# A decoder layer: the second normalisation's scaling on VectorE, and four smaller moves in the instruction order

## The chip, the cores and the metric

One NeuronCore of a Trainium2 chip runs the kernel. The time is the device time of one execution in microseconds (us); lower is better. TensorE (PE) multiplies matrices into PSUM banks, VectorE (DVE), ScalarE (ACT) and GpSimd (POOL) work on rows, and the queue of SyncE (SP) issues the DMAs. Each engine runs its own instruction list in order; semaphores tie the lists together. VectorE, ScalarE and GpSimd are written by hand here in their exact order, so moving a call moves everything behind it on that engine.

## The reference

A pre-norm decoder layer on x of 8 batches x 112 tokens x 512 features, in fp32:

```python
x = x + attn(layernorm(x))              # window mask: all queries of a batch get one row (see below)
x = x + xattn(layernorm(x), ctx)        # 16 heads of 32, 257 image keys and 118 text keys, two softmaxes
x = x + ffn(layernorm(x))               # 8 experts, gate/up/down of 512x512, golden-ratio routing weights
```

With 112 tokens every pair is masked out in the first attention, so its output is the mean of the values of the batch. The cross attention projects queries, image keys and values, text keys and values, applies an RMS norm to queries and keys over all 512 features, and adds the outputs of the two softmaxes before the output projection Wo.

## The kernel before

**Precision.** A matmul of two fp32 operands is made of three faster passes: each operand is split into a rounded "hi" part (ScalarE, `hi`) and the remainder "lo" (VectorE or GpSimd, `lo`), and `mm3` (L316 to L320) issues hi*hi, hi*lo and lo*hi.

**Units and the ring.** The dense work of the first half of the kernel is cut into units (`UNITS`, L67 to L85): `k0..k3` of a batch are its four blocks of keys, `v0..v2` its values, `s` the sums of the squared keys (for the RMS norm), `vl` the last image key's values of all batches, `q` the queries, `pv` a step's probabilities times values, `o` a 128-token tile of the output projection, `t2` the transpose of a normalised tile, `lg` the router logits. A unit writes one of two PSUM banks, in turn by its number in `UNITS`. TensorE may begin unit u only when the reader of unit u-2 has read its bank:

```python
def begin(unit):
    u = AT[unit]
    if u >= 2:
        pe.wait_ge(fill_out[u % 2], u // 2)
    return RING[u % 2]
```

The readers are ScalarE for keys, values and queries, and VectorE for `s` (`key_mean`, L1286), for `pv` (`diagonal`, L1431), for `o` (`x2_add`, L1442) and, as the last of two readers, for `t2` (`xt_rest`, `t_parts`).

**Opening.** Batches 0 and 1 have their keys and values projected and the first residual is added (`x1_add`, `ln1_sums`, `x1_norm`), its tiles are transposed (`transpose_x1`), and the queries follow. GpSimd sums the squared keys of a batch (`key_squares`, L1790); unit `s` multiplies those sums by ones.

**Attention loop.** There are N = 32 steps: step n is batch b = n // 4, head group g = n % 4 of four heads. In step n TensorE runs `pv(n-1)`, two of the three transposes of the probabilities of step n (`turn(n, 0)`, `turn(n, 1)`), the scores of step n+2, the first dense unit of `STEPS[n]`, `turn(n, 2)` and the second dense unit (L736 to L757). VectorE (`attend`, L1495) starts a step with `reciprocals(n + 1)`, then adds the residual of the output tile, takes the row maxima of step n+2 and copies `turn(n, 2)`; GpSimd scales the probabilities of step n+1 (`normalise`, L1841); ScalarE (`attend`, L1055) copies the two transposes (`turned`), computes the exponentials of the four heads of step n+2 (`exps`) and copies dense units out.

**The last batch and a half.** From step 24 (m = n - 24) the dense units are no longer keys and values but the output projection of tile m (`o`), and from step 26 the transpose of tile m-2 (`t2`). The second layer norm sits between the two: VectorE adds the tile to X (`x2_add`), takes mean and variance (`x2_sums`), ScalarE takes the root (`x2_root`), VectorE refines it (`x2_rstd`), and ScalarE scales the tile (`x2_norm`, L1019) for TensorE's transpose and ScalarE's and VectorE's splits. Wo is split in four pieces (`wo_split` on ScalarE, `wo_rest` on VectorE, steps 22 and 23). `add_bias` (L1818) on GpSimd adds the output bias to a tile of X in the steps that `BIAS_STEPS` names.

**Experts.** After the loop the experts run, from about 320 us to the end, the first with plain products and the others with seven block products for each of gate and up.

Of the kernel before, what the change touches and what calls it, by code (L numbers as in the profile page):

```python
# [9 lines left out]
ALU = mybir.AluOpType  # L10
# [3 lines left out]
P = 128  # L14
# [5 lines left out]
N = B * G  # L20
# [44 lines left out]

RING = (6, 7)
UNITS = [("kt", t, c) for t in range(2) for c in range(C)]  # L67
UNITS += [(u, 0) for u in ("k0", "k1", "k2", "k3", "v0", "v1", "s", "v2")] + [("vl",)]
UNITS += [(f"k{c}", 1) for c in range(C)] + [("q", 0, c) for c in range(C)]
UNITS += [("v0", 1), ("s", 1), ("qs", 0)] + [("q", 1, c) for c in range(C)] + [("v1", 1), ("v2", 1)]  # L70

QSTEP = 8

BIAS_STEPS = (2, 6, 10, 11, 14, 15, 18)

STEPS = [((u, b), (v, b)) for b in range(2, B - 1) for u, v in (("k0", "k1"), ("v0", "k2"), ("v1", "k3"), ("v2", "s"))]
STEPS += [((u, B - 1), (v, B - 1)) for u, v in (("k0", "k1"), ("k2", "k3"), ("v0", "s"), ("v1", "v2"))]
# [31 lines left out]
def decoder(nc, x, ctxT, ctx_txt, ctx_last, wkv, wo_attn, bo4, wkT, wkiT, wvT, wviT, wqT, woT, ob, cols,  # L109
            wg, wu, wd, wr, out):  # L110
    with ExitStack() as ctx:
# [14 lines left out]
        def sem(name):  # L126
            return ctx.enter_context(nc.semaphore(name))
# [17 lines left out]
        mcorr = at("mcorr", 2240, [P, 1])  # L145
        means = at("means", 2496, [P, D])
        nmax, psums, prec = (at(n, 4544 + 128 * i, [S, G, R, 2]) for i, n in enumerate(("nmax", "psums", "prec")))
        nmr = at("nmr", 4928, [P, NT])
        tril = at("tril", 5056, [P, E, E])
        vlast = at("vlast", 5312, [B, D])  # L150

# [100 lines left out]
        def operands(t, s, u):  # L252
# [42 lines left out]
        score_mm, max_done, exp_done, rec_done, norm_done, turn_mm, pt01_done, pt2_done = (  # L295
            sem(n) for n in ("score_mm", "max_done", "exp_done", "rec_done", "norm_done", "turn_mm", "pt01_done",
                             "pt2_done"))
        wo_hi_done, wo_lo_done, ot_hi_done, ot_lo_done, ln2_var, ln2_root, ln2_done, xn2_done = (
            sem(n) for n in ("wo_hi_done", "wo_lo_done", "ot_hi_done", "ot_lo_done", "ln2_var", "ln2_root",
                             "ln2_done", "xn2_done"))  # L300
        xt_hi_done, wr_zero, wr_hi_done, wr_lo_done, router_act, router_dve = (
            sem(n) for n in ("xt_hi_done", "wr_zero", "wr_hi_done", "wr_lo_done",
                             "router_act", "router_dve"))
# [135 lines left out]
        def _(pe):  # L439
# [117 lines left out]
            for j in range(4, NT):  # L557
                broadcast(j)
            values(0, 1)
            square_sums(0)  # L560
            values(0, 2)
            last_values()


# [171 lines left out]
            for n in range(N):  # L736
                if n:
                    pv(n - 1)
                turn(n, 0)
                turn(n, 1)  # L740
                if n + 2 < N:
                    scores(n + 2)
                if n == QSTEP:
                    query_sums(1)
                if n == N - 2:

                    first_product(0, 0, 0, False)
                if n >= 4 * (B - 2) + 2:

                    turn(n, 2)  # L750
                    dense(STEPS[n][0])
                else:
                    dense(STEPS[n][0])
                    turn(n, 2)
                dense(STEPS[n][1])
                if n == N - 2:
                    first_product(0, 0, 1, False)  # L757
# [89 lines left out]
        def _(act):  # L847
# [168 lines left out]
                act.wait_ge(ln2_var, b + 1)  # L1016
                root(lnr0[:, b:b + 1], lnx[:, b:b + 1]).then_inc(ln2_root, 1)

            def x2_norm(b):  # L1019
                act.wait_ge(ln2_done, b + 1)  # L1020
                if b >= 2:
                    act.wait_ge(fill_mm, AT["t2", b - 2] + 1)
                act.activation(xn2[b % 2][:], X[:, b, :], ACT.Identity, bias=nmr[:, b:b + 1],
                               scale=rstd[:, b:b + 1]).then_inc(xn2_done, 1)

            def xt_out(b):
                u = ("t2", b)
                act.wait_ge(fill_mm, AT[u] + 1)
# [26 lines left out]
            def attend(n):  # L1055
                b, g = divmod(n, G)
                m = n - 4 * (B - 2)
                turned(n, 0)
                turned(n, 1)
                if g == 0 and b and b < B - 1:  # L1060
                    key_root(b + 1)
                if n == QSTEP + 2:
                    query_root(1)
                if 0 <= m < NT - 2:
                    split_o(m + 1)
                if m == NT - 1:
                    x2_root(m - 1)
                if m >= 2:

                    xt_out(m - 2)  # L1070
                if m == NT - 1:
                    x2_norm(m - 1)
                first = STEPS[n][0] if m < 2 else None
                if n + 2 < N:
                    exps(n + 2, 0, 1)
                dense_out(first)
                if n + 2 < N:
                    exps(n + 2, 1, 2)
                if n + 2 < N:
                    exps(n + 2, 2, 3 if m >= 1 else 4)  # L1080
                if m == 6:
                    split_e(0, 1, 2, C)
                if 1 <= m < NT - 1:
                    x2_root(m - 1)
                    if n + 2 < N:
                        exps(n + 2, 3, 4)

                dense_out(STEPS[n][1])
                if 1 <= m < NT - 1:
                    x2_norm(m - 1)  # L1090
                if g == 1 and b + 3 < B:
                    ctx_split(b + 3)
                if n == N - 10:
                    wo_split(0)
                    wo_split(1)
                elif n == N - 9:
                    split_o(0)
                    wo_split(2)
                    wo_split(3)
                elif n == N - 7:  # L1100
                    act.wait_ge(wr_zero, 2)
                    act.wait_ge(d_wr, 16)
                    hi(wr_hi[:, :, 0:E], wr_raw[:, :, :]).then_inc(wr_hi_done, 1)
                elif n == N - 6 or n == N - 5:
                    split_e(0, 0, n - N + 6, n - N + 7)
                elif n == N - 4:
                    split_e(0, 0, 2, C)
                elif n == N - 3:
                    split_e(0, 1, 0, 2)
# [34 lines left out]

            split_o(NT - 1)
            x2_root(NT - 1)
            x2_norm(NT - 1)
            silus(0, 0, 0)
            silus(0, 0, 1)
            logits_out(0)  # L1150
# [79 lines left out]
        def _(dve):  # L1230
# [150 lines left out]
            x1_norm(0)  # L1381
            x1_norm(1)
            ctx_rest(1)
            key_mean(0)
            ln1_sums(1)
            for i in range(2):
                dve.wait_ge(wq_hi_done, i + 1)
                lo(wq_lo[i][:], wq_raw[i][:], wq_hi[i][:]).then_inc(wq_lo_done, 1)
            xt1_rest(0)
            x1_norm(2)  # L1390
            xt1_rest(1)
# [57 lines left out]
                ln_sums((b,))  # L1449
                dve.tensor_scalar(lnx[:, b:b + 1], mv[:, b, 1:2], LN_EPS, None, ALU.add).then_inc(ln2_var, 1)  # L1450

            def x2_rstd(b):
                s = slice(b, b + 1)
                dve.wait_ge(ln2_root, b + 1)
                refine(rstd[:, s], lnr0[:, s], lna[:, s], lnx[:, s]).then_inc(dve_own, 1)
                dve.wait_ge(dve_own, own.next())
                dve.scalar_tensor_tensor(nmr[:, s], mv[:, b, 0:1], -1.0, rstd[:, s], ALU.mult, ALU.mult).then_inc(ln2_done, 1)

            def xt_rest(b):
                u = ("t2", b)  # L1460
# [34 lines left out]
            def attend(n):  # L1495
# [17 lines left out]
                if m >= 5:  # L1513
                    if m < NT:
                        x2_sums(m - 1)
                    if m == NT - 1:
                        x2_rstd(m - 1)
                    turned(n)
                    t_parts(m - 2)
                else:  # L1520
                    turned(n)
                    if m >= 1:
                        x2_sums(m - 1)
# [6 lines left out]
                if b and b < B - 1:  # L1530
                    if g == 0:
                        key_refine(b + 1)
                    elif g == 1:
                        key_norm(b + 1, 0)
                        if m == 1:
                            x2_rstd(0)
                        key_norm(b + 1, 1)
                    elif g > 1:
                        key_norm(b + 1, g)
                if 2 <= m < NT - 1:  # L1540
                    x2_rstd(m - 1)
                if g == 2 and b + 3 < B:
                    ctx_rest(b + 3)
                if n == QSTEP + 2:
# [147 lines left out]
                t_rests(j)  # L1692
            x2_add(NT - 1)
            x2_sums(NT - 1)
            x2_rstd(NT - 1)
            product(0, 0, 0)
            product(0, 0, 1)
            t_parts(NT - 1)
# [312 lines left out]
```

## Time and profile before

| | |
|---|---|
| median of 3 runs | 764.56 us (763.76 to 764.69) |
| profiled execution | 764.23 us, its span 762.4 us, granted TensorE clock 1.00 |
| busy in the span | PE 740.3 us (97%), weight loads 625.1, DVE 497.7 (65%), ACT 382.4 (50%), POOL 495.8 (65%) |
| TensorE's idle time | 22.1 us, of which 8.6 at the start |
| longest chain | PE 80% of the span, DVE 10%, POOL 5% |

A timeline row gives the start of a group of like instructions from the start of the span, the length of the group, engine, line, operation, output and inputs, and in brackets the engine's idle time ahead of it with what ended that. Two starts on one engine subtracted give the time that passed there. The next instruction of VectorE or ScalarE starts some 0.1 us before the written end of the one before it.

### The profile page before, as it was taken

The numbers are of one execution on the slowest core, as the hardware profiler recorded it, in microseconds if no ns is written. First come the engines' busy times: TensorE is split into PE (matmuls) and PEld (weight loads), VectorE is DVE, ScalarE is ACT, GpSimd is POOL, SyncE is SP. The second block draws the span as 40 slices with busy tenths as digits, with TensorE's granted clock in tenths as the row PEclk, the third lists the DMA queues.
The fourth block names the chain that finished last, engine by engine and source line by source line (L and its number), as shares of the span: only waits on it lengthen the run. The fifth ranks groups of instructions, "written<-read, shape, count | busy, mean of one in ns | idle before, by whom it ended". The sixth has DMA issues, their size and how long they took to land.

```text
span 762.4 us, 12382 instructions
## 1 busy us (share of the span) xinstructions
PE 740.3 (97%) x4605; PEld 625.1 (82%) x4605; DVE 497.7 (65%) x837; ACT 382.4 (50%) x955; POOL 495.8 (65%) x407
## 2 busy tenths in 40 slices
PE   5999999999999998999999999999999999999998
PEld 4879787777777766889899898898898898898986
DVE  5578666779787798758646548449358367466473
ACT  4633678788787789645244333234133333334220
POOL 2854258788887676629397948947758668659500
PEclk9999999999999999999999999999999999999999
DMA  8621011011010111250012031021111111120102
GB/s 338 257 74 43 1 42 43 2 43 43 2 44 1 58 56 57 74 189 1 1 72 94 1 111 55 24 88 55 56 56 56 55 56 57 56 80 30 56 1 96
DMA packets 21434, 48.12 MB, mean 63 GB/s; under 512 B 1920, under 2 KB 3456, under 8 KB 20864
## 3 DMA queue, kind: packets, MB, share of 16 engines
q1 hardware_dynamic: 21376, 47.34, 17.6%
q8 instruction: 37, 0.61, 0.3%
q14 instruction: 21, 0.17, 0.1%
HBM read 43.65 MB, written 1.84 MB: 60 GB/s over the span
## 4 chain that ended last, share of the span: by engine, by line
PE 80%; DVE 10%; POOL 5%; issue 3%; ACT 2%; DMA 1%; SPq 0%; DVEq 0%; ACTq 0%; POOLq 0%
PE ps L318 24%; PE ps L319 23%; PE ps L320 23%; PE ps L635 3%; POOL prob L1846 3%; PE ps L618 2%; DVE tmp L1618 2%; DVE blk L1623 2%; PE ps L651 2%; DVE h_lo L1234 1%; DVE nmax L1418 1%; DVE u L1618 1%; DMA txt_raw<-in_ctx_txt 1%; ACT prob L993 1%; POOL ksq L1779 1%
## 5 line engine op out<-in xcount | busy, mean ns | idle before, releaser
L1846 POOL TENSOR_TENSOR prob<-prob,prec 112x1028 f32<-112x1028 f32 x64 | 91.7, 1455 | 35.6 <-DVE prec L1423 34.8
L993 ACT ACTIVATE prob<-ps,nmax 112x257 f32<-112x257 f32 (+1 forms) x256 | 103.2, 426 | 15.2 <-DVE nmax L1418 15.2
L1948 POOL TENSOR_TENSOR w_res<-w_raw,w_hi 128x512 fp32r<-128x512 f32 x56 | 89.8, 1614 | 29.6 <-ACT w_hi L852 29.0
L1634 DVE SCALAR_TENSOR_TENSOR acc<-ps,wtok,acc 128x512 f32<-128x512 f32 x56 | 41.7, 748 | 72.8 <-PE ps L320 72.7
L318 PE MATMUL ps<-ed_hi,h_hi 128*128 128x512 f32 x224 | 88.0, 393 | 1.1 <-DVE h_lo L1234 0.9
L319 PE MATMUL ps<-ed_lo,h_hi 128*128 128x512 f32 x224 | 87.3, 390 | 0.0
L320 PE MATMUL ps<-ed_hi,h_lo 128*128 128x512 f32 x224 | 87.3, 390 | 0.0
L319 PE MATMUL ps<-t_lo,w_hi 128*128 128x448 f32 x224 | 82.0, 366 | 0.0
L318 PE MATMUL ps<-t_hi,w_hi 128*128 128x448 f32 x224 | 81.9, 365 | 0.0
L1857 POOL TENSOR_TENSOR ed_lo<-ed_raw,ed_hi 128x512 fp32r<-128x512 f32 x32 | 41.2, 1317 | 53.7 <-ACT ed_hi L852 53.7
L1418 DVE TENSOR_REDUCE nmax<-ps 112x1 f32<-112x257 f32 (+1 forms) x192 | 65.2, 409 | 11.6 <-PE ps L618 11.4
L1184 ACT ACTIVATE blk<-blk 128x896 f32<-128x896 f32 x28 | 26.7, 954 | 90.7 <-DVE blk L1618 90.7
L852 ACT ACTIVATE h_hi<-blk 128x896 fp32r<-128x896 f32 x28 | 26.8, 958 | 89.8 <-DVE blk L1623 89.8
L1948 POOL TENSOR_TENSOR s_lo<-s_raw,w_hi 128x512 fp32r<-128x512 f32 x42 | 65.7, 1565 | 0.0
L318 PE MATMUL ps<-xt_hi,w_hi 128*128 128x448 f32 x168 | 61.5, 366 | 0.0
L319 PE MATMUL ps<-xt_lo,w_hi 128*128 128x448 f32 x168 | 61.5, 366 | 0.0
L852 ACT ACTIVATE w_hi<-s_raw 128x512 fp32r<-128x512 f32 x42 | 26.1, 620 | 60.8 <-POOL s_raw L1944 60.8
L993 ACT ACTIVATION_READ_ACCUMULATOR prob<-ps,nmax 112x1 f32 x256 | 54.9, 215 | 0.0
L635 PE MATMUL ps<-ident,prob 112*128 112x112 f32 (+1 forms) x384 | 49.4, 264 | 4.9 <-ACT pt L1000 4.0
L635 PEld LDWEIGHTS ps<-ident,prob 112*128 112x128 f32 (+1 forms) x384 | 39.1, 139 | 16.7 <-ACT pt L1000 7.8
L318 PEld LDWEIGHTS ps<-ed_hi,h_hi 128*128 128x128 f32 x224 | 42.0, 188 | 12.5 <-DVE h_lo L1234 3.2
L320 PEld LDWEIGHTS ps<-ed_hi,h_lo 128*128 128x128 f32 x224 | 42.0, 188 | 8.8
(287 smaller groups left out, 2027.7 us busy)
## 6 DMA issues: line engine op xcount, KB each, us to landing
ed_raw<-in_wd SPq DMA_DIRECT2D x8, 1024.0 KB, 5.5
w_raw<-in_wg SPq DMA_DIRECT2D x7, 1024.0 KB, 5.5
w_raw<-in_wu SPq DMA_DIRECT2D x7, 1024.0 KB, 5.6
ctx_raw<-in_ctxT SPq DMA_DIRECT2D x8, 768.0 KB, 4.6
txt_raw<-in_ctx_txt SPq DMA_DIRECT2D x2, 944.0 KB, 6.6
X<-in_x SPq DMA_DIRECT2D x1, 1792.0 KB, 11.9
acc<-X SPq DMA_DIRECT2D x7, 256.0 KB, 4.7
out<-acc SPq DMA_DIRECT2D x7, 256.0 KB, 2.0
```

The costliest lines, as they stand in the source:

```text
L318: pe.matmul(o, wh, xh, start=first, stop=False)
L319: pe.matmul(o, wh, xl, start=False, stop=False)
L320: return pe.matmul(o, wl, xh, start=False, stop=last)
L635: mm = pe.transpose(ps[0:k, 4 + t % 2, r * S:(r + 1) * S], prob[n % G][:, r, t * P:t * P + k], ident[0:S, 0:S])
L852: return act.activation(o, i, ACT.Copy)
L993: act.activation(prob[g][:, r, k0:k1], ps[0:S, r, k0:k1], ACT.Exp, bias=nmax[:, g, r, kind:kind + 1], accum_out=psums[:, g, r, kind:kind + ...
L1184: act.activation(blk[i][:], blk[i][:], ACT.Silu).then_inc(block_silu, 1)
L1418: dve.tensor_reduce(nmax[:, g, r, kind], ps[0:S, r, k0:k1], AX.X, ALU.max, negate=True).then_inc(max_done, 1)
L1634: dve.scalar_tensor_tensor(acc[:, j, :], ps[:, down_bank(e, j), :], wtok[:, j, e:e + 1], acc[:, j, :], ALU.mult, ALU.add).then_inc(acc_don ...
L1846: pool.tensor_tensor(p, p, prec[:, g, :, kind:kind + 1].to_broadcast([S, R, k1 - k0]), ALU.mult)\
L1857: pool.tensor_tensor(lo[:, c0:c1, :], raw[:, c0:c1, :], f(w[:, c0:c1, :]), ALU.subtract)\
L1948: pool.tensor_tensor(results[u][i], sources[u][i], f(w_hi[u][i][:]), ALU.subtract).then_inc(w_lo_done[u], 1)
```

## The change

Six edits in one:

1. Opening. Unit `v2` of batch 0 stands ahead of unit `s` of batch 0, in `UNITS` and in TensorE's order, and VectorE runs `key_mean(0)` behind `ln1_sums(1)` and both `lo` splits of Wq instead of ahead of them.
2. `BIAS_STEPS`: the tile biases of steps 2, 6, 10, 11, 14, 15, 18 are at 2, 6, 10, 14, 15, 18, 19. So step 11 has none any longer and step 19 has one.
3. ScalarE copies the values of a step behind the exponentials of two heads instead of one; copies of keys stay behind one.
4. ScalarE splits all four pieces of Wo in step 22 instead of two in step 22 and two in step 23.
5. The scaling of a tile by the second layer norm is one `tensor_scalar` (subtract, multiply) on VectorE directly behind the refinement, instead of VectorE's product for the bias and ScalarE's activation.
6. From step 26 TensorE runs the dense unit `t2` ahead of `turn(n, 2)`, as in all steps before, and no longer behind it.

```diff
-UNITS += [(u, 0) for u in ("k0", "k1", "k2", "k3", "v0", "v1", "s", "v2")] + [("vl",)]
+UNITS += [(u, 0) for u in ("k0", "k1", "k2", "k3", "v0", "v1", "v2", "s")] + [("vl",)]
-BIAS_STEPS = (2, 6, 10, 11, 14, 15, 18)
+BIAS_STEPS = (2, 6, 10, 14, 15, 18, 19)
@@ TensorE, opening
             values(0, 1)
+            values(0, 2)
             square_sums(0)
-            values(0, 2)
             last_values()
@@ TensorE, step n
-                if n >= 4 * (B - 2) + 2:
-                    turn(n, 2)
-                    dense(STEPS[n][0])
-                else:
-                    dense(STEPS[n][0])
-                    turn(n, 2)
+                dense(STEPS[n][0])
+                turn(n, 2)
                 dense(STEPS[n][1])
@@ ScalarE
-            def x2_norm(b):
-                act.wait_ge(ln2_done, b + 1)
-                if b >= 2:
-                    act.wait_ge(fill_mm, AT["t2", b - 2] + 1)
-                act.activation(xn2[b % 2][:], X[:, b, :], ACT.Identity, bias=nmr[:, b:b + 1],
-                               scale=rstd[:, b:b + 1]).then_inc(xn2_done, 1)
@@ ScalarE, step n (its calls of x2_norm go too)
                 first = STEPS[n][0] if m < 2 else None
+                heads = 1 if first and first[0][0] == "k" else 2
                 if n + 2 < N:
-                    exps(n + 2, 0, 1)
+                    exps(n + 2, 0, heads)
                 dense_out(first)
                 if n + 2 < N:
-                    exps(n + 2, 1, 2)
-                if n + 2 < N:
-                    exps(n + 2, 2, 3 if m >= 1 else 4)
+                    exps(n + 2, heads, 3 if m >= 1 else 4)
@@
                 if n == N - 10:
-                    wo_split(0)
-                    wo_split(1)
+                    for c in range(C):
+                        wo_split(c)
                 elif n == N - 9:
                     split_o(0)
-                    wo_split(2)
-                    wo_split(3)
@@ VectorE, opening
             ctx_rest(1)
-            key_mean(0)
             ln1_sums(1)
             for i in range(2):
                 dve.wait_ge(wq_hi_done, i + 1)
                 lo(wq_lo[i][:], wq_raw[i][:], wq_hi[i][:]).then_inc(wq_lo_done, 1)
+            key_mean(0)
             xt1_rest(0)
@@ VectorE, called where x2_rstd was
-            def x2_rstd(b):
+            def x2_norm(b):
                 s = slice(b, b + 1)
                 dve.wait_ge(ln2_root, b + 1)
                 refine(rstd[:, s], lnr0[:, s], lna[:, s], lnx[:, s]).then_inc(dve_own, 1)
                 dve.wait_ge(dve_own, own.next())
-                dve.scalar_tensor_tensor(nmr[:, s], mv[:, b, 0:1], -1.0, rstd[:, s], ALU.mult, ALU.mult).then_inc(ln2_done, 1)
+                if b >= 2:
+                    dve.wait_ge(fill_mm, AT["t2", b - 2] + 1)
+                dve.tensor_scalar(xn2[b % 2][:], X[:, b, :], mv[:, b, 0:1], rstd[:, s], ALU.subtract, ALU.mult).then_inc(xn2_done, 1)
```

## Rows read from the trace of the kernel before

**Rows 1.** Busy time by stretch, one row a stretch: engines, instructions, granted clock, DMA share.

```profile
260.00:320.00 60.00, 54.43 (x508) 40.73 (x507) 50.22 (x143) 51.10 (x172) 40.10 (x32) 1.00 0.12 37
320.00:740.00 420.00, 419.07 (x1988) 369.43 (x1984) 248.40 (x272) 149.40 (x207) 279.27 (x191) 1.00 0.17 60
```

**Rows 2.** TensorE's waits: line, releaser, total us, times, longest.

```profile
PE ps L635 <- ACT pt L1000: 4.0, 6, 1.2
...
PE ps L318 <- DVE kx L1289: 0.7, 1, 0.7
```

**Rows 3.** Timeline, 52 to 60 us: start, length, engine, line, operation, idle before.

```profile
52.04 0.73 POOL L1799 TENSOR_TENSOR ksum<-ksum,ksq 128x258 f32<-128x258 f32 x1
...
52.87 0.67 PE L490 MATMUL ps<-ksum,ones 128*128 128x258 f32 x2 [0.71 <-issue]
...
55.42 0.54 DVE L1289 TENSOR_SCALAR kx<-ps 128x376 f32<-128x376 f32 x1
...
58.21 2.35 DVE L1234 TENSOR_TENSOR wq_lo<-wq_raw,wq_hi 128x1536 fp32r<-128x1536 f32 x2
...
59.09 0.28 PE L318 MATMUL ps<-ctx_hi,wki_hi 128*128 128x258 f32 x1
```

**Rows 4.** Timeline, 86 and 181 to 198 us: VectorE, GpSimd, VectorE, GpSimd twice, TensorE.

```profile
85.90 0.62 DVE L1319 SCALAR_TENSOR_TENSOR qa<-qa,qr 128x448 f32<-128x448 f32 x1
...
181.71 1.65 POOL L1820 TENSOR_TENSOR X<-X,ob_sb 128x512 f32<-128x512 f32 x1
...
182.26 1.58 DVE L1319 SCALAR_TENSOR_TENSOR qsq<-qsq,KX 128x448 f32<-128x448 f32 x1
...
184.81 2.84 POOL L1846 TENSOR_TENSOR prob<-prob,prec 112x1028 f32<-112x1028 f32 x2 [1.45 <-DVE prec L1423]
...
193.86 3.22 POOL L1846 TENSOR_TENSOR prob<-prob,prec 112x1028 f32<-112x1028 f32 x2
...
197.14 0.99 PE L635 MATMUL ps<-ident,prob 112*128 112x112 f32 x8 [0.41 <-POOL prob L1846]
```

**Rows 5.** Timeline, 236 to 258 us: ScalarE, VectorE, TensorE.

```profile
236.74 0.60 ACT L887 ACTIVATE VR<-ps 128x512 f32<-128x512 f32 x1 [1.33 <-PE ps L320]
...
239.76 0.20 DVE L1423 RECIPROCAL prec<-psums 112x8 f32<-112x8 f32 x1 [1.37 <-ACT prob L993]
...
257.99 0.98 PE L635 MATMUL ps<-ident,prob 112*128 112x112 f32 x8 [0.49 <-POOL prob L1846]
```

**Rows 6.** Timeline, 267 to 270 us: VectorE, TensorE.

```profile
267.63 1.95 DVE L1234 TENSOR_TENSOR wo_lo<-wo_raw,wo_hi 128x512 fp32r<-128x512 f32 x2 [1.95 <-ACT wo_hi L852]
...
269.69 0.47 PE L318 MATMUL ps<-wo_hi,ot_hi 128*128 128x512 f32 x1 [0.48 <-issue]
```

**Rows 7.** Timeline, 275 to 310 us: VectorE five times, ScalarE.

```profile
275.19 0.20 DVE L1423 RECIPROCAL prec<-psums 112x8 f32<-112x8 f32 x1
...
287.94 0.20 DVE L1423 RECIPROCAL prec<-psums 112x8 f32<-112x8 f32 x1
...
298.56 0.69 DVE L1234 TENSOR_TENSOR xt_lo<-ps,xt_hi 128x512 fp32r<-128x512 f32 x1 [0.46 <-ACT xt_hi L852]
...
302.09 0.20 DVE L1423 RECIPROCAL prec<-psums 112x8 f32<-112x8 f32 x1
...
309.53 0.20 DVE L1423 RECIPROCAL prec<-psums 112x8 f32<-112x8 f32 x1
...
295.04 0.81 ACT L1023 ACTIVATE xn<-X,nmr,rstd 128x512 f32<-128x512 f32 x1
```

**Rows 8.** Timeline: VectorE row scalings at 62, 71 us, a refinement at 313, GpSimd beside them.

```profile
62.42 0.54 DVE L1277 TENSOR_SCALAR xn<-X,mv,rstd 128x512 f32<-128x512 f32 x1
...
70.61 1.04 DVE L1277 TENSOR_SCALAR xn<-X,mv,rstd 128x512 f32<-128x512 f32 x1
...
312.70 1.21 DVE L1240 SCALAR_TENSOR_TENSOR lna<-lna,lnx 128x1 f32<-128x1 f32 x1
...
312.61 2.53 POOL L1857 TENSOR_TENSOR eu_lo<-eu_raw,eu_hi 128x512 fp32r<-128x512 f32 x2
```

More of the change, by code:

```diff
@@ L147, in decoder @@
         nmax, psums, prec = (at(n, 4544 + 128 * i, [S, G, R, 2]) for i, n in enumerate(("nmax", "psums", "prec")))
-        nmr = at("nmr", 4928, [P, NT])
         tril = at("tril", 5056, [P, E, E])
@@ L297, in decoder @@
                              "pt2_done"))
-        wo_hi_done, wo_lo_done, ot_hi_done, ot_lo_done, ln2_var, ln2_root, ln2_done, xn2_done = (
-            sem(n) for n in ("wo_hi_done", "wo_lo_done", "ot_hi_done", "ot_lo_done", "ln2_var", "ln2_root",
-                             "ln2_done", "xn2_done"))
+        wo_hi_done, wo_lo_done, ot_hi_done, ot_lo_done, ln2_var, ln2_root, xn2_done = (
+            sem(n) for n in ("wo_hi_done", "wo_lo_done", "ot_hi_done", "ot_lo_done", "ln2_var", "ln2_root", "xn2_done"))
         xt_hi_done, wr_zero, wr_hi_done, wr_lo_done, router_act, router_dve = (
@@ L1070, in attend @@
                     xt_out(m - 2)
-                if m == NT - 1:
-                    x2_norm(m - 1)
                 first = STEPS[n][0] if m < 2 else None
+                heads = 1 if first and first[0][0] == "k" else 2
                 if n + 2 < N:
-                    exps(n + 2, 0, 1)
+                    exps(n + 2, 0, heads)
                 dense_out(first)
                 if n + 2 < N:
-                    exps(n + 2, 1, 2)
-                if n + 2 < N:
-                    exps(n + 2, 2, 3 if m >= 1 else 4)
+                    exps(n + 2, heads, 3 if m >= 1 else 4)
                 if m == 6:
@@ L1088, in attend @@
                 dense_out(STEPS[n][1])
-                if 1 <= m < NT - 1:
-                    x2_norm(m - 1)
                 if g == 1 and b + 3 < B:
@@ L1146, in _ @@
             x2_root(NT - 1)
-            x2_norm(NT - 1)
             silus(0, 0, 0)
@@ L1516, in attend @@
                     if m == NT - 1:
-                        x2_rstd(m - 1)
+                        x2_norm(m - 1)
                     turned(n)
@@ L1535, in attend @@
                         if m == 1:
-                            x2_rstd(0)
+                            x2_norm(0)
                         key_norm(b + 1, 1)
@@ L1540, in attend @@
                 if 2 <= m < NT - 1:
-                    x2_rstd(m - 1)
+                    x2_norm(m - 1)
                 if g == 2 and b + 3 < B:
@@ L1694, in _ @@
             x2_sums(NT - 1)
-            x2_rstd(NT - 1)
+            x2_norm(NT - 1)
             product(0, 0, 0)
```

## The prediction

> **What bounds the kernel.** I read the page's busy list first: TensorE works for 97% of the span, so a change can only win where TensorE stands still or add places where it does. The view by stretches says where: from 320 us on TensorE is busy for 419.07 of 420 us, while from 260 to 320 us it is busy for 54.43 of 60 [rows 1]. TensorE's list of waits names the cause: 4.0 us in six waits for ScalarE's copies of the turned probabilities, against 0.7 us once for VectorE's `key_mean` [rows 2]. Then I followed the timeline at each of the five places that the diff touches and asked which wait ends last there. Nothing in the kernel runs by a clock of its own at these places: the loads are issued well ahead, so a microsecond that TensorE gains or loses before 320 us moves the rest of the kernel as a block. The forecast is therefore a sum over places.
>
> **Edit 1, the opening: a loss of 1.5 us.** TensorE waited for unit `s`, because GpSimd's sum of squares ended at 52.04 + 0.73 = 52.77; it had stood for 0.71 us by the row [rows 3]. With `v2` (about 2.7 us of matmuls) ahead of `s` that wait is covered. But the units share two banks. `s` of batch 0 becomes unit 15, and the first key unit of batch 1 is unit 17: `begin` makes it wait for the eighth read of the odd bank. The odd units before it are four text-key units, two key units, `v1` and `s`, so the eighth read is `key_mean(0)` on VectorE. Before, that unit was gated by ScalarE's copy of `v2`, and `key_mean(0)` ran at 55.42. Now it runs behind `ln1_sums(1)` and the two Wq splits. VectorE has no gap there: `key_mean` began at 55.42, and the last of the moved block ended at 58.21 + 2.35 = 60.56 [rows 3]. The same instructions in another order end at the same time, so the bank comes free at 60.56 and the keys of batch 1 start at about 60.6 in place of 59.09: 60.6 - 59.1 = 1.5 us lost. What follows (transposes, ScalarE's split, VectorE's rest, next transpose) hangs on those units, so nothing takes it up later. Bounds: not under 1.3, as only the small instructions of the block can overlap better, not over 1.8.
>
> **Edit 2, the bias of step 11: a gain of 1.1 us.** GpSimd adds a bias from 181.71 to 183.36. VectorE's last step of the query refinement starts inside that, at 182.26, and takes 1.58 us; the same instruction took 0.62 at 86 us [rows 4]. VectorE is so 0.96 us late for `reciprocals(13)` and for `key_mean(4)`. The second costs TensorE the 0.7 us of [rows 2]; the first releases GpSimd at 184.81, which then has work without a gap up to `normalise(14)`, 193.86 + 3.22 = 197.08, and TensorE stands for 0.41 us until that [rows 4]. So up to 0.7 + 0.4 = 1.1 us come back, and VectorE's 0.96 nearly suffices for both, with edit 3 giving ScalarE's exponentials a few tenths ahead. Bounds 0.7 and 1.2. The biases that slide to steps 14, 15 and 18 meet what the old ones met there.
>
> **Edits 2 and 3 at step 19: a gain of 0.5 us.** ScalarE stood for 1.33 us before it could copy the values at 236.74, with three heads of exponentials still to do; `reciprocals(21)` came at 239.76, after VectorE had waited 1.37 us for them [rows 5]. From copy to reciprocal are 3.0 us, 0.6 for the copy and so 0.8 a head. With a second head ahead of the copy the exponentials end up to 0.8 us earlier. GpSimd starts its chain (scaling, text squares, scaling, key squares, scaling) on that reciprocal and ends it where TensorE waits 0.49 us at 257.99 [rows 5]. The new bias of step 19 runs in GpSimd's gap, but can stretch VectorE's key scaling beside it as in step 11, which leaves some 0.55 of the 0.8 us. That still covers the 0.49. Bounds 0 and 0.5. In the other value steps the copy waits for TensorE longer than a head takes, or for 0.3 us less (step 11, where the copy would end with VectorE's own copy that TensorE awaits); I cost those at nothing, and at 0.1 us each if that cover is gone.
>
> **Edit 4, Wo's splits.** VectorE stood for 1.95 us until ScalarE had split the third piece, and then took 1.95 for two pieces up to 269.58; TensorE's first output projection began at 269.69, 0.48 us of idle ahead of it by the row [rows 6]. With all pieces split in step 22 (ScalarE then does two more of about 0.5 us in a step where TensorE needs nothing from it for over a microsecond) VectorE goes straight through four pieces and is 2.5 us earlier. TensorE wins that wait and the one for ScalarE's copy before it, about 0.9 us in all; VectorE keeps 1.9 us at the reciprocals at 275.19, the rest going into a wait for the scores of step 26 and a collision of the key refinement with GpSimd.
>
> **Edits 5 and 6, steps 25 to 30: from 0.9 to 2.7 us.** ScalarE was what every loop hung on: it scaled a tile for 0.81 us at 295.04 [rows 7] and only then copied the probabilities for which TensorE waited. Taking this off shortens ScalarE's round by 0.7 to 0.8 us, and TensorE's own work would allow as much: its 5.6 idle us of [rows 1] in some seven steps are 0.8 us a step. What is late next is VectorE. Its rounds, reciprocal to reciprocal, were (287.94 - 275.19)/2 = 6.4, then (302.09 - 287.94)/2 = 7.1, then 309.53 - 302.09 = 7.4 us [rows 7]. The first two had no idle time. Each gets a scaling of 0.54 [rows 8] (0.45 with the overlap of neighbours) for a product that cost some 0.1 to 0.2: +0.35, so 6.75. The next two had waits for ScalarE, of which the 0.46 of [rows 7] is one; they lose most of these and get the scaling: 6.7. The last had about a microsecond of such waits: 6.6. VectorE's lead at the reciprocal of 309.53 is then 1.9 - 2 x 0.35 + 2 x 0.4 + 0.8 = 2.8 us. TensorE follows VectorE here, since `t2` of a tile may begin only when `x2_add` of the next has read the bank, and step 31 waits for VectorE's copy behind the last scaling; 0.1 of the lead goes there. So 2.7 us up to 320 us, the 0.9 of edit 4 among them. Edit 6 alone changes the order of 0.4 us pieces; without edit 5 it would win nothing, with it the transposed tile reaches ScalarE without the copy in between. Bounds: 0.9 (VectorE gives everything back) and 5.0 (no VectorE bound, those 5.6 us nearly gone).
>
> **A rule against this edit.** A VectorE scaling of this very form took 0.54 us at 62 us, and 1.04 at 71 us, when GpSimd was squaring queries; a one-column refinement took 1.21 us beside GpSimd's split at 312.61 [rows 8]. The Trainium skill ("SBUF — State Buffer", section "SBUF: two separate sides") says that VectorE and GpSimd share one pair of ports as an exclusive lock, held for a whole instruction, while ScalarE has ports of its own. The trace agrees, with the 1.04 and 1.21 above. By that rule alone the scaling was better off on ScalarE; where it falls into GpSimd's gap, as I place it in steps 25 to 29, it costs nothing extra.
>
> **Sum.** +1.5 - 1.1 - 0.5 - 2.7 = -2.8 us. The profiled execution took 764.23 us, 1.8 more than its span, so 761.4; it lies 0.33 us under the median of the runs, so against that median 764.56 - 2.8 = **761.8 us**.
>
> **Rivals.** A measurement of this kernel can tell about 0.2%, 1.5 us, from no change.
> - *TensorE bounds the last rounds* (13%). For it: ScalarE's wait is the 4.0 us of [rows 2]. Against it: VectorE's rounds without idle time were 6.4 us before anything is added. Then steps 24 to 31 win 5.0: +1.5 - 1.1 - 0.5 - 5.0 = -5.1, 759.5 us.
> - *The middle gives nothing* (14%). The collision of step 11 only moves to another GpSimd instruction, and step 19's bias takes what the exponentials win: +1.5 - 2.7 = -1.2, 763.4 us, no change that can be told.
> - *Slower, the port lock* (18%, of them 8% slower). In steps 26 to 30 GpSimd's gap shrinks with the round, refinement and scaling of each tile meet its splits, and each meeting costs about 1.0 us for a small instruction (1.21 against the 0.20 of a reciprocal of eight columns [rows 7, 8]) or 0.5 for the scaling. From the second microsecond lost in this way (-2.8 + 1.3 = -1.5) the result is within 0.2%; it is slower by over 0.2% from 4.3 us on, about four meetings: 766.1 us and more.
> - The forecast as summed has 55%; its own range is 760.4 to 763.0.
>
> Faster: 55% + 13% = 68%; same: 14% + 10% = 24%; slower 8%. The range 759.5 to 764.3 leaves out the slow end and a little at the fast end.
>
> **What would show it.** Right: keys of batch 1 start at about 60.6 us behind VectorE's `key_mean`, with over a microsecond of TensorE idle; no wait for `kx` at 184; TensorE's waits for `pt` by ScalarE mostly gone, rounds of 6.7 us in steps 26 to 29 with VectorE near full; TensorE busy as before from there on. Wrong: if the opening shows no idle, or if VectorE's refinements beside GpSimd take over a microsecond in several steps.

## The result, and the profile after

The changed kernel took 767.85 us (median of 7 runs, 765.63 to 768.49) against 764.56 (7 runs, 763.76 to 765.93) of the kernel before: ratio 1.0036, interval 1.0023 to 1.0049, so 2.8 us slower by the ratio (3.3 by the medians), where 2.8 us faster was forecast. The profiled execution took 767.85 us, its span 766.4 us, at a granted clock of 0.993 over the whole span.

First TensorE's list of waits (line, releaser, total us, times, longest):

```profile
PE ps L649 <- issue: 3.4, 2, 2.7
PE ps L316 <- DVE kx L1268: 2.1, 1, 2.1
PE ps L666 <- DVE X L1424: 1.8, 3, 0.8
PE ps L649 <- DVE xt_lo L1213: 1.0, 1, 1.0
...
PE ps L633 <- POOL prob L1828: 0.4, 1, 0.4
```

The waits for ScalarE's copies, 4.0 us in [rows 2], are gone, as intended; in their place TensorE stands 1.8 us for VectorE's residual additions (`X`) and 1.0 us for its split (`xt_lo`). Two single waits are longer than any that was there after the start (1.2 us): 2.1 us for `kx` and 2.7 us with no releaser named ("issue"). The view by stretches (length, busy time of PE, weight loads, DVE, ACT, POOL, granted clock, DMA share, GB/s) shows a second thing, which was not in [rows 1]: the clock column.

```profile
260.00:320.00 60.00, 54.41 (x479) 41.42 (x478) 53.49 (x140) 45.28 (x164) 39.58 (x32) 0.97 0.10 36
320.00:740.00 420.00, 418.48 (x1995) 369.28 (x1994) 245.17 (x269) 148.55 (x207) 278.27 (x191) 0.99 0.18 60
315.00:320.00 5.00, 3.31 (x35) 3.02 (x36) 3.14 (x7) 0.79 (x2) 0.46 (x1) 0.62 0.00 0
320.00:325.00 5.00, 4.24 (x35) 3.45 (x34) 3.39 (x10) 1.53 (x3) 0.43 (x1) 0.50 0.41 144
325.00:330.00 5.00, 5.00 (x22) 4.53 (x21) 1.65 (x2) 0.00 (x0) 1.03 (x1) 0.86 1.01 376
```

Around the end of the 2.7 us wait TensorE fell to the lower of its two levels, 1.2 in place of 2.4 GHz, and stayed there for about 10.2 us: by the clock of the last three rows 3.8 us of the first, all 5.0 of the second and 1.4 of the third. The seven executions differ in this: three have a granted clock of 0.993, four one of 0.998, and none 1.0. VectorE's busy time from 260 to 320 us rose from 50.22 to 53.49 us.

To find where time came and went I took the start of each step's `pv` product in both traces and subtracted. The start differs between executions (the first matmul of the profiled ones came at 8.6 to 10.4 us), so only differences between two places of one line count. In these two the first key product came at 35.33 and 35.34 us, so here the shift at pv(0) is the opening's own:

| start of | pv(0) | pv(8) | pv(11) | pv(12) | pv(16) | pv(20) | pv(23) | pv(25) | pv(29) | pv(30) | pv(31) | end |
|---|---|---|---|---|---|---|---|---|---|---|---|---|
| after minus before, us | +1.63 | +1.20 | +1.22 | +0.23 | +0.73 | +0.46 | -0.14 | -1.53 | -1.50 | +0.69 | +2.77 | +4.0 |

Up to step 29 the kernel was 1.5 us ahead, and 3.1 us better than at pv(0). Then 5.5 us were lost, 4.3 of them between pv(29) and pv(31): 2.2 up to pv(30), where the wait is, and 2.1 up to pv(31), at half clock. The timeline there (GpSimd, ScalarE, VectorE, TensorE; start, length, engine, line, idle before):

```profile
310.46 5.00 POOL L1839 TENSOR_TENSOR eu_lo<-eu_raw,eu_hi 128x512 fp32r<-128x512 f32 x4
...
311.68 1.05 ACT L845 ACTIVATE eu_hi<-eu_raw 128x1024 fp32r<-128x1024 f32 x1
...
309.89 0.63 DVE L1217 TENSOR_TENSOR lna<-lnr 128x1 f32<-128x1 f32 x1 [0.50 <-ACT lnr L851]
310.55 1.20 DVE L1219 SCALAR_TENSOR_TENSOR lna<-lna,lnx 128x1 f32<-128x1 f32 x1
311.79 3.68 DVE L1221 SCALAR_TENSOR_TENSOR rstd<-lna,lnr 128x1 f32<-128x1 f32 x1
315.51 0.55 DVE L1439 TENSOR_SCALAR xn<-X,mv,rstd 128x512 f32<-128x512 f32 x1
315.97 0.61 DVE L1408 COPY pt<-ps 120x448 f32<-120x448 f32 x1
...
316.69 1.35 PE L649 MATMUL ps<-pt,VR 128*32 128x112 f32 x24 [2.67 <-issue]
```

The last step of the refinement is an instruction on one column of 128 rows. It took 0.16 us in the steps before; here it took 3.68, and ended when GpSimd's four splits of the expert weights did (310.46 + 5.00 = 315.46). Behind it on VectorE stood the scaling and the third copy of the turned probabilities (315.97), and TensorE's `pv` stood for that copy. Before, the same refinement had met the first two splits, its second and third instruction for 1.21 us each ([rows 8] and the first row below), and then a gap. The lines of the kernel before that say why there was a gap:

```profile
313.94 1.21 DVE L1242 SCALAR_TENSOR_TENSOR rstd<-lna,lnr 128x1 f32<-128x1 f32 x1
...
317.22 2.50 POOL L1857 TENSOR_TENSOR eu_lo<-eu_raw,eu_hi 128x512 fp32r<-128x512 f32 x2 [2.08 <-ACT eu_hi L852]
...
315.38 0.81 ACT L1023 ACTIVATE xn<-X,nmr,rstd 128x512 f32<-128x512 f32 x1 [1.68 <-DVE nmr L1457]
316.10 1.04 ACT L852 ACTIVATE eu_hi<-eu_raw 128x1024 fp32r<-128x1024 f32 x1
```

ScalarE's scaling of the tile waited for VectorE's refinement (1.68 us), and its `eu_hi` split stood behind that scaling in its order. GpSimd's second pair of splits needs `eu_hi`. So the scaling on ScalarE was also a gate: GpSimd could not fill the gap until VectorE had refined. Edit 5 took the gate away. ScalarE split at 311.68, at once, and GpSimd never paused.

The opening, in the order of [rows 3]:

```profile
52.05 0.75 POOL L1781 TENSOR_TENSOR ksum<-ksum,ksq 128x258 f32<-128x258 f32 x1
...
54.71 0.60 PE L488 MATMUL ps<-ksum,ones 128*128 128x258 f32 x2
...
57.78 2.35 DVE L1213 TENSOR_TENSOR wq_lo<-wq_raw,wq_hi 128x1536 fp32r<-128x1536 f32 x2
60.05 0.54 DVE L1268 TENSOR_SCALAR kx<-ps 128x376 f32<-128x376 f32 x1
...
60.64 0.39 PE L316 MATMUL ps<-ctx_hi,wki_hi 128*128 128x258 f32 x1 [2.05 <-DVE kx L1268]
```

The 0.71 us ahead of `s` are gone, `key_mean` ran at 60.05 behind the Wq splits, and the keys of batch 1 began at 60.64 after 2.05 us of idle.

Steps 11 to 15. First the changed kernel, with the rows of [rows 4] and ScalarE's copy of the values, then the one before:

```profile
183.42 0.63 DVE L1298 SCALAR_TENSOR_TENSOR qsq<-qsq,KX 128x448 f32<-128x448 f32 x1
...
194.49 0.60 ACT L880 ACTIVATE VR<-ps 128x512 f32<-128x512 f32 x1 [0.60 <-PE ps L318]
...
196.40 1.77 DVE L1280 SCALAR_TENSOR_TENSOR KR<-KR,col,ka 128x258 f32<-128x258 f32 x1
198.09 0.81 DVE L1282 SCALAR_TENSOR_TENSOR KR<-KX,col,ka 128x118 f32<-128x118 f32 x1
...
194.09 3.22 POOL L1828 TENSOR_TENSOR prob<-prob,prec 112x1028 f32<-112x1028 f32 x2
197.27 0.61 POOL L1780 TENSOR_TENSOR ksq<-KR 128x258 f32<-128x258 f32 x1
...
199.00 0.90 PE L616 MATMUL ps<-KR,QF 32*112 32x376 f32 x8 [0.65 <-issue]
```

```profile
194.27 0.60 ACT L887 ACTIVATE VR<-ps 128x512 f32<-128x512 f32 x1 [1.39 <-PE ps L320]
...
196.17 1.20 DVE L1301 SCALAR_TENSOR_TENSOR KR<-KR,col,ka 128x258 f32<-128x258 f32 x1
197.29 0.33 DVE L1303 SCALAR_TENSOR_TENSOR KR<-KX,col,ka 128x118 f32<-128x118 f32 x1
...
197.71 0.79 POOL L1798 TENSOR_TENSOR ksq<-KR 128x258 f32<-128x258 f32 x1 [0.62 <-ACT KR L876]
```

The query refinement at 183.42 takes 0.63 in place of 1.58 us, worth 1.0 us. But GpSimd's pause of 0.62 us at 197 us is gone too (ScalarE began the copy to `KR` at 196.56, before at 197.12), and VectorE's key scaling beside it takes 1.77 and 0.81 in place of 1.20 and 0.33 us, at which the scores of step 16 start 0.65 us late. It looks like step 30 on a small scale, but no run holds GpSimd back here, so that is argued and not shown. The earlier copy to `KR` comes from edit 3: ScalarE's idle time before the values' copy of that step fell from 1.39 to 0.60 us, and the copy to `KR` came the same 0.8 us earlier in its round.

### The profile page after: what moved, and what is told of

Its sections match the earlier page's. It is cut to its first block, busy times and chain, and to the rows that moved or that the text cites. A ratio compares the mean times of both kernels' runs of the same rounds, so it can differ in the third digit from the quotient of the medians.

```text
span 766.4 us, 12347 instructions
## 1 busy us (share of the span) xinstructions
PE 742.6 (97%) x4605; PEld 628.0 (82%) x4605; DVE 497.6 (65%) x837; ACT 379.0 (49%) x948; POOL 494.6 (65%) x407
## 4 chain that ended last, share of the span: by engine, by line
PE 80%; DVE 13%; POOL 3%; issue 2%; DMA 1%; ACT 0%; SPq 0%; DVEq 0%; POOLq 0%; ACTq 0%
PE ps L316 24%; PE ps L317 23%; PE ps L318 23%; PE ps L633 4%; PE ps L616 3%; PE ps L649 2%; DVE tmp L1600 2%; POOL prob L1828 2%; DVE blk L1605 1%; DVE nmax L1397 1%; DVE stats L1225 1%; DVE h_lo L1213 1%; DVE u L1600 1%; DMA txt_raw<-in_ctx_txt 1%; DVE pt L1408 1%
## 5 line engine op out<-in xcount | busy, mean ns | idle before, releaser
L317 PEld LDWEIGHTS ps<-ed_lo,h_hi 128*128 128x128 f32 x224 | 42.1, 188 | 8.5
```

What stands on the lines that cost most here:

```text
L317: pe.matmul(o, wh, xl, start=False, stop=False)
```

## The experiments

The kernel before ran beside each batch of four, on the same chip; the last four rows ran on another chip than the eight above them. "Ratio" is to the kernel before in the same batch, so ratios compare across batches; at this size 0.001 is 0.76 us. Whole results first:

| kernel | median us (lowest to highest) | ratio [interval] |
|---|---|---|
| the changed kernel | 767.85 (765.63 to 768.49) | 1.0036 [1.0023, 1.0049] |
| edit 1 undone | 764.43 (762.84 to 766.52) | 0.9996 [0.9984, 1.0007] |
| GpSimd waits | 762.47 (761.05 to 763.90) | 0.9967 [0.9955, 0.9979] |
| copy first | 768.76 (767.16 to 770.27) | 1.0052 [1.0037, 1.0067] |
| edit 5 undone | 763.10 (761.09 to 764.37) | 0.9971 [0.9958, 0.9983] |
| GpSimd waits, edit 1 undone | 760.08 (759.87 to 760.65) | 0.9943 [0.9931, 0.9955] |
| GpSimd waits, `key_mean` first | 759.31 (758.74 to 760.42) | 0.9932 [0.9920, 0.9944] |
| before with edit 1 | 766.75 (765.56 to 768.63) | 1.0031 [1.0020, 1.0043] |
| before with edits 2, 3 | 762.83 (761.77 to 763.49) | 0.9974 [0.9965, 0.9983] |
| before with edit 4 | 763.22 (761.99 to 765.07) | 0.9981 [0.9971, 0.9990] |
| before with edit 6 | 763.64 (762.67 to 764.91) | 0.9990 [0.9981, 0.9999] |
| before with edits 4, 6 | 762.58 (761.16 to 763.75) | 0.9974 [0.9961, 0.9986] |
| GpSimd waits, `key_mean` first, edit 5 undone | 759.12 (758.89 to 759.81) | 0.9932 [0.9919, 0.9944] |

**Edit 1 undone.** Units, square sums and `key_mean(0)` as before; all else changed.

```diff
-... "v0", "v1", "v2", "s")]
+... "v0", "v1", "s", "v2")]
-            values(0, 2)
             square_sums(0)
+            values(0, 2)
```

> The changed kernel with edit 1 alone undone (unit s ahead of v2 again, key_mean(0) ahead of the first sums). My theory of the opening: TensorE's keys of batch 1 wait for a bank that VectorE frees 1.6 us later, and nothing takes that up. Then this kernel is 1.6 us faster than the changed one, about 766.2 us, with keys of batch 1 at about 59.1 us and no wait for kx over 1 us; the loss at step 30 (a VectorE refinement of 3.7 us beside GpSimd, then a half clock) stays. Rival: the opening's loss is absorbed by later waits; then the time stays at 767.9 us.

The kernel is as fast as the one before: 1.0036 has become 0.9996, so the opening cost 0.4% of the time, 3.1 us. That is more than the 1.6 us I expected; edit 1 alone (below) costs 2.4 us, and the intervals leave room for both. The refinement is starved as in the changed kernel (3.68 us again, TensorE 2.67 us idle at `pv(30)`). In the profiled execution, however, the clock stayed up:

```profile
315.00:320.00 5.00, 3.59 (x66) 3.04 (x67) 3.81 (x10) 1.47 (x3) 0.00 (x0) 1.00 0.18 11
```

Of its twelve executions seven have a granted clock of 0.998 to 1.0 (762.84 to 763.66 us, and one of 765.20) and five one of 0.995 or 0.996 (765.30 to 766.52). So the same wait cost 2.2 us by itself (pv(29) at -2.54, pv(30) at -0.35) and in five of twelve executions an estimated 2.1 more through the clock (medians 763.52 and 765.62). It is an estimate, since the kernel before spreads over 2.9 us at clocks of 0.999 and 1.0 (763.68 to 766.61). From pv(30) to the end this execution lost 3.7 us less than that of the changed kernel (-0.35 to -0.78 against +0.69 to +3.98), with the same instructions there: that is what the 10.2 us of half clock cost.

**GpSimd waits.** The scaled tile of step 30 must be there before GpSimd splits the last expert pieces.

```diff
                 elif m >= 6:
+                    pool.wait_ge(xn2_done, NT - 1)
                     for c in range(2 * (m - 6) ...
```

> The changed kernel, in which GpSimd waits in step 30 for VectorE's scaling of tile 5 before it splits the expert's up weights. Lock theory: the 3.68 us refinement is VectorE waiting for the ports behind four GpSimd splits in a row. Without them it takes 0.16 us, TensorE's wait of 2.7 us at pv(30) falls under 0.5, the granted clock stays at 1.00, and the time is that of the sum up to step 29, 1.5 to 2.5 us below the kernel before: 762.0 to 763.5 us. Rival, VectorE is overloaded with the scaling whoever runs beside it: the wait only moves to step 31 or to the transposes, the time stays above 766 us.

VectorE's refinement and scaling, and GpSimd's splits behind them:

```profile
312.12 0.63 DVE L1217 TENSOR_TENSOR lna<-lnr 128x1 f32<-128x1 f32 x1 [0.51 <-ACT lnr L851]
312.78 0.16 DVE L1219 SCALAR_TENSOR_TENSOR lna<-lna,lnx 128x1 f32<-128x1 f32 x1
312.97 0.16 DVE L1221 SCALAR_TENSOR_TENSOR rstd<-lna,lnr 128x1 f32<-128x1 f32 x1
313.17 0.55 DVE L1439 TENSOR_SCALAR xn<-X,mv,rstd 128x512 f32<-128x512 f32 x1
...
313.80 5.01 POOL L1839 TENSOR_TENSOR eu_lo<-eu_raw,eu_hi 128x512 fp32r<-128x512 f32 x4 [1.06 <-DVE xn L1439]
```

The same instruction takes 0.16 in place of 3.68 us, GpSimd stands 1.06 us for it, and TensorE has no wait at `pv(30)`. One added wait takes the kernel from 1.0036 to 0.9967, 5.3 us. This is the theory's main test, and it holds; the rival, a VectorE overloaded whoever runs beside it, would have left it above 766 us. Edit 1 is still in: the profiled execution (763.06 us) shows 3.4 us at half clock behind the opening's wait and a granted clock of 0.998. So do three more by that figure, 763.69 to 763.90 at 0.997; the other six, at 1.0, are at 761.05 to 761.88 and 763.45.

**Copy first.** VectorE copies the probabilities ahead of the refinement in step 30.

```diff
-                    if m == NT - 1:
-                        x2_norm(m - 1)
                     turned(n)
+                    if m == NT - 1:
+                        x2_norm(m - 1)
```

> The changed kernel, in which VectorE in step 30 copies the turned probabilities before it refines and scales tile 5. The lock stays: the refinement still takes over 2 us. Theory, the price is paid because TensorE's pv(30) stands behind that instruction: pv(30) is then not late, the transposed tile 5 in step 31 is by under 1 us, the clock stays at 1.00 and the time is 762.5 to 764 us. Rival, the transpose of tile 5 waits as long as pv(30) did: 766 us or more and a half clock again.

```profile
312.17 5.00 POOL L1839 TENSOR_TENSOR eu_lo<-eu_raw,eu_hi 128x512 fp32r<-128x512 f32 x4
...
313.25 0.62 DVE L1408 COPY pt<-ps 120x448 f32<-120x448 f32 x1 [2.16 <-PE ps L633]
313.79 3.40 DVE L1217 TENSOR_TENSOR lna<-lnr 128x1 f32<-128x1 f32 x1
...
319.48 0.66 PE L666 MATMUL ps<-ident,xn 128*128 128x128 f32 x4 [2.18 <-DVE xt_lo L1213]
```

`pv(30)` is now in time, but the refinement (its first instruction this time) is held for 3.40 us up to 317.19, where GpSimd ends, and TensorE stands 2.18 us for the tile's transpose instead. Half clock follows that too, for 3.4 us. The rival of this experiment, that the transpose waits as long, came true; at 1.0052 the kernel is no faster than the changed one (the intervals overlap). Moving what waits doesn't help; GpSimd must leave the refinement room.

**Edit 5 undone.** ScalarE scales, edits 1 to 4 and 6 stay.

```diff
                 dense_out(STEPS[n][1])
+                if 1 <= m < NT - 1:
+                    x2_norm(m - 1)        # ScalarE, as before
```

> The changed kernel with edit 5 undone: ScalarE scales the tiles again, edits 1 to 4 and 6 stay. If edit 5 brings the port lock and with it the loss, this kernel has no refinement over 1.3 us in step 30, a granted clock of 1.00, TensorE waits for ScalarE's pt again (about 3 us in all) and takes 763 to 764 us, by +1.6 of edit 1 and -1.1, -0.5 and -0.9 of edits 2 to 4 against the kernel before. Rival, the loss comes from edits 1 to 4 or 6: it stays above 766 us.

No instruction of the refinement takes over 1.21 us, without any added wait: the gate through ScalarE is back. Yet TensorE's waits for ScalarE's copies are down from 4.0 to 1.1 us, where I had expected about 3, and from pv(23) to pv(31) this kernel wins 2.75 us on the one before, against 1.96 with the scaling on VectorE and GpSimd's wait. The prediction had said that edit 6 wins nothing without edit 5; the next batches test that.

**GpSimd waits, edit 1 undone.** Both edits as above.

> The changed kernel with GpSimd's wait ahead of the splits of the expert weights and with edit 1 taken back; edits 2 to 6 kept. Theory (the opening of edit 1 costs 1.5 us or more, the starved refinement at step 30 costs the rest): both losses are gone together, so ratio to before about 0.9945 (4 us faster: the steps up to 29 give 3.2 to 3.5, the rest from the half clock that no longer follows a wait of TensorE), with the keys of batch 1 at 59.1 us after the start and no refinement over 1.3 us. Rival (the two losses are one, or the opening costs nothing by itself because the kernel takes it up later): the ratio is that of the wait alone, 0.997.

0.9943 was measured for 0.9945 expected, with both waits of two microseconds gone. The losses are separate, and within the intervals they add. (All five executions lie within 0.8 us, but that can be chance: the kernel before has neither wait and spreads over 2.5 us beside it.)

**GpSimd waits, `key_mean` first.** TensorE keeps edit 1's order; VectorE goes back to its old one.

```diff
             ctx_rest(1)
+            key_mean(0)
             ln1_sums(1)
             ...
-            key_mean(0)
```

> As the kernel with GpSimd's wait, TensorE keeps the order of edit 1 (v2 ahead of the key sums), but VectorE's key_mean(0) is put back ahead of the first sums and the two Wq splits. Theory (the loss of the opening is the bank that waits for key_mean behind that block): TensorE's wait of 2.1 us for kx is gone, the keys of batch 1 start at about 58.4 us, and the ratio is 0.9935, 0.7 us better than with edit 1 taken back whole. Rival (key_mean ahead makes the small sums and the splits late, and the transposes of the first tiles wait for them): no wait for kx, but one of about 1 us a few units on; ratio 0.9945 to 0.996.

```profile
55.67 0.55 DVE L1268 TENSOR_SCALAR kx<-ps 128x376 f32<-128x376 f32 x1
...
58.51 0.28 PE L316 MATMUL ps<-ctx_hi,wki_hi 128*128 128x258 f32 x1
```

`key_mean` runs at 55.67 and the keys start at 58.51 with no idle. Counted from the first key product (35.44 us here, 35.34 before), pv(0) starts 0.72 us earlier than in the kernel before, as the 0.7 us wait ahead of `s` would give. So TensorE's half of edit 1 is a gain and VectorE's half the whole loss. From 60 to 65 us TensorE was idle for 0.11 us in all: the rival did not come true.

**Before with edit 1.**

> The kernel before with edit 1 alone. Theory (1.5 us of wait at 60 us, and now and then half clock after it): 1.5 to 3 us slower, ratio 1.002 to 1.004, with TensorE's 2.1 us wait for kx. Rival (what edit 1 loses is slack that the loops take up by step 8): ratio within 0.1% of 1.

```profile
60.41 0.54 DVE L1289 TENSOR_SCALAR kx<-ps 128x376 f32<-128x376 f32 x1
...
61.00 0.58 PE L318 MATMUL ps<-ctx_hi,wki_hi 128*128 128x258 f32 x1 [2.07 <-DVE kx L1289]
```

```profile
60.00:65.00 5.00, 4.00 (x20) 4.00 (x21) 0.95 (x2) 0.75 (x2) 0.38 (x1) 0.66 0.50 158
```

Slower, as the theory said. The opening's wait is 2.07 us, and the profiled execution shows 3.4 us at half clock right after it, whose cost is 1.6 us (against the kernel before the keys are at +1.91 and pv(0) at +3.51; 0.36 of both is the later start of this execution). The loops take nothing of it up: the shift is 3.5 us from pv(0) to pv(31). Five executions have a granted clock of 0.999 or 1.0 (765.56 to 766.22 us), five one of 0.997 or 0.998 (767.28 to 768.63).

**Before with edits 2 and 3.**

> The kernel before with edits 2 and 3 alone (the bias moved from step 11 to 19, the values' copy behind two heads). The prediction gave them 1.1 + 0.5 = 1.6 us, ratio 0.998. The trace of the changed kernel says 1.0 us at step 11, 0.7 us given back at the scores of step 16 (GpSimd's gap before the keys' squares has closed and VectorE's key scaling beside it takes 1.77 in place of 1.20 us), 0.2 more up to step 20: a gain of 0.5 us, ratio 0.9993. Rival: the loss at step 16 belongs to the later start of the changed kernel's loops and not to the edits, then 0.998.

```profile
195.39 1.77 DVE L1300 SCALAR_TENSOR_TENSOR KR<-KR,col,ka 128x258 f32<-128x258 f32 x1
...
196.27 0.62 POOL L1797 TENSOR_TENSOR ksq<-KR 128x258 f32<-128x258 f32 x1
```

The loss at step 16 belongs to these two edits and not to the later start: the same 1.77 us as in the changed kernel, GpSimd without its pause. But 0.9974 is 2.0 us, where I had expected 0.5; I had left off at step 20. By the starts the two edits win 0.28 us before pv(4), 0.15 before pv(8) and 1.0 before pv(12); 0.7 go back at the scores of step 16, and 0.16 before pv(16), 0.28 before pv(20) and 0.58 before pv(23) follow: 1.7 in all. The two edits were not run apart.

**Before with edit 4; with edit 6; with both.** Three kernels, edits as in the diff of the change.

> The kernel before with edit 4 alone (ScalarE splits all four pieces of Wo in one step). By the prediction: 0.9 us at steps 23 and 24, of it nothing lost later, ratio 0.9988; VectorE's 1.95 us wait for the third piece gone. Rival (the loops' rounds hang on ScalarE, which does the same work in all, so the gain is given back as a longer wait for ScalarE's copy a step later): ratio 1.000 within 0.0005.

> The kernel before with edit 6 alone (in the last steps TensorE projects the tile before it turns the last probabilities). The prediction said that without edit 5 this wins nothing: ratio 1.000. Against it stands the kernel with ScalarE scaling again, which won 2.75 us in steps 23 to 31 with edits 4 and 6: if that is the order, ratio 0.9975, about 1.9 us, with TensorE's waits for ScalarE's copies (4.0 us in six) down to one or two.

> The kernel before with edits 4 and 6. Theory (their gains add and the middle's edits don't matter for them): 2.7 us faster, ratio 0.9965, steps 23 to 31 2.7 us shorter. Rival (the gain of 2.75 us needs edit 3, which takes an instruction's wait out of ScalarE's loop): ratio 0.998 or more.

```profile
264.36 2.49 DVE L1232 TENSOR_TENSOR wo_lo<-wo_raw,wo_hi 128x512 fp32r<-128x512 f32 x4
```

```profile
PE ps L635 <- ACT pt L995: 1.3, 4, 0.7
```

VectorE splits all four pieces in one go. Between pv(23) and pv(31) edit 4 wins 1.40 us, edit 6 wins 1.37 and both win 2.74; the ratios give 1.5, 0.8 and 2.0. The rival for edit 4, that the gain is given back, is out; for edit 6 I had expected 1.9 us. Edit 6 alone takes the waits for ScalarE's copies from 4.0 to 1.3 us. That both together measure less than the sum by the ratios is within the intervals.

**GpSimd waits, `key_mean` first, edit 5 undone.**

> The fastest kernel so far (GpSimd waits, VectorE's key_mean(0) first, ratio 0.9932) with the scaling back on ScalarE. Theory (edit 5 costs 0.8 us in steps 24 to 30, because VectorE sets the round, and saves 0.35 us outside the span): 0.4 to 0.8 us faster than that kernel, ratio 0.9924. Rival (edit 5 pays once GpSimd is held back, by ScalarE's free time at the end of the attention): ratio 0.994 to 0.995.

Neither came true: 0.9932, the same as with the scaling on VectorE. Between pv(23) and pv(31) it is 0.88 us faster (2.85 against 1.97), but its execution time is 1.8 us above its span, like that of the kernel before (764.23 against 762.4), where every kernel with edit 5 has 1.4 to 1.5 us (767.85 against 766.4). The spans of the two profiled executions are 758.0 us each; the one with edit 5 had started 1.04 us earlier by pv(0).

## Why the prediction was wrong

The failed step is in "Edits 5 and 6, steps 25 to 30": "step 31 waits for VectorE's copy behind the last scaling; 0.1 of the lead goes there". That term measured 2.7 us of TensorE's idle time ahead of `pv(30)`, a shift of 2.2 us, and 3.7 us more through the clock behind it. In steps 25 to 29, where I placed the scaling in GpSimd's gap, it did cost nothing extra. For the last tile the sum took the gap as given too, but it was made by ScalarE's scaling, which edit 5 removes. The row that showed the collision stood in [rows 8], one instruction long, 1.21 us; what ended GpSimd's gap was not followed back. The slower rival had the right mechanism, GpSimd's splits beside the refinement, but priced a meeting at 1.0 us and asked for four of them, and the sign of being wrong asked for refinements of over a microsecond "in several steps". One step was enough: one instruction of 3.68 us, 3.5 over its 0.16 alone and 2.5 over the 1.21 that it took there before.

- *Edit 1, +1.5 us*: right in mechanism and place, 60.64 for 60.6, and +1.63 at pv(0). Not seen: the half clock that such a wait brings in about half of the executions, 1.6 us where it does. Measured in all 2.4 us (1.0031).
- *Edit 2, -1.1 us*: -1.0 at step 11, and no wait for `kx` there, as forecast. But 0.7 came back at the scores of step 16, by the rows through edit 3's earlier copy to `KR`, a term that I had put at nothing.
- *Edits 2 and 3 at step 19, -0.5 us*: -0.85 at steps 20 to 23, and 0.4 at steps 4 and 8 that I had costed at nothing. The middle together: 1.7 us by the trace, 2.0 by the ratio, for 1.6; that the size fits is luck in part, since the 0.7 lost and the 0.4 and 0.35 won beyond the forecast were all missing from it.
- *Edit 4, 0.9 of 2.7 us*: 1.4: 1.0 by pv(24), as forecast, and 0.4 more by pv(25), which I had kept as VectorE's lead.
- *Edit 6, nothing without edit 5*: wrong, it wins 1.4 us alone by the trace and 0.8 by the ratio: the order of TensorE by itself takes its waits for ScalarE's copies from 4.0 to 1.3 us.
- *Edit 5*: VectorE's rounds came out as worked out, 6.74, 6.77, 7.10, 6.63 and 6.50 us between the reciprocals from 273.65 to 307.39 us (forecast 6.75 twice, 6.7 twice and 6.6; the third is 0.4 long), and not one scaling was stretched. TensorE followed VectorE, as forecast, for the 1.8 and 1.0 us of waits above. But by the starts the scaling costs 0.8 to 0.9 us between pv(23) and pv(31), and 0.35 us come back outside the span. With GpSimd held back the ratio is 0.9932 with edit 5 and without; without that wait edit 5 costs 5.0 us (1.0036 against 0.9971).
- *Sum*: with GpSimd's wait added, the six edits give 2.5 us (0.9967) for the forecast 2.8. The one meeting turned the sign. That 2.5 lies so near to 2.8 is partly luck: edit 1 cost 2.4 for 1.5, and pv(23) to pv(31) gave 2.0 for 2.7, while the middle gave 1.7 to 2.0 for 1.6; what is left over lies within the intervals, 0.9 us either way for this ratio alone.

The Trainium skill ("SBUF — State Buffer", section "SBUF: two separate sides") has the shared port pair as an exclusive lock that goes to whichever instruction starts first, for the whole of it. The runs agree that VectorE is held while GpSimd's split runs (3.68 against 0.16 us once GpSimd is held back), but by that rule alone a wait should end with GpSimd's current instruction, by an estimate from the rows after at most some 1.25 us (5.00 / 4), as the two of 1.21 us did; 3.68 and 3.40 us are 2.9 and 2.7 of them.

**Open.** In step 30 the refinement's second instruction got through after one split, the third only after three more. Why the port changes hands at some borders between GpSimd's instructions and not at others, no run here shows. Why half clock follows a wait of 2 to 2.7 us in some executions and not in others is open as well; TensorE's idle time before it was the same in the profiled executions that show it and in those that don't: 2.67 us at `pv(30)` in both; in the opening 2.07 and 2.08 us with half clock, 2.05 to 2.08 without.

## What to carry to other kernels

Before an operation is taken off an engine, look at who waits behind it in that engine's order: here ScalarE's scaling was what kept GpSimd's second pair of long splits away from VectorE's small, urgent instructions. When an engine is made faster, ask which pauses of GpSimd close, and add a wait there if VectorE's next instruction stands between TensorE and its work. Split a bundle and time each part: here one half of edit 1 and one meeting behind edit 5 hid gains of 0.68%, and the whole was 0.36% slower.

## What the hardware showed

- A one-column VectorE instruction beside four back-to-back GpSimd splits took 3.68 us (in two kernels) and 3.40 us (in a third), beside two splits 1.21 us, with the splits held back 0.16.
- Half clock (1.2 GHz) came after TensorE had stood for 2.07 to 2.67 us, for 3.4 or 10.2 us, and not in every execution of the same kernel. The 3.4 us cost 1.6 (edit 1 alone), the 10.2 us 3.7 (the changed kernel against edit 1 undone, pv(30) to the end).
- The execution lies 1.8 to 1.9 us above the span in all executions of the kernels where ScalarE scales and 1.4 to 1.5 where VectorE does; why, no run shows.
